# Loading weights over x ahead of a wait, and summing the last tiles between chunks

**Trace summary.** One profiled execution on the slowest core, in us unless ns is written; L12 is line 12 of the kernel. 1 busy time (PEld: TensorE's weight loads), 2 busy tenths in 40 slices (PEclk: granted clock), 3 DMA queues, 4 the chain that ended last, 5 costly groups with the idle time before them and its releaser, 6 DMA issues.

```text
span 1685.8 us, 26594 instructions
## 1 busy us (share of the span) xinstructions
PE 1604.5 (95%) x8010; PEld 1174.7 (70%) x8010; DVE 973.8 (58%) x2829; ACT 624.0 (37%) x1299; POOL 1048.3 (62%) x1085
## 2 busy tenths in 40 slices
PE   5589999999799999999999999999999999999995
PEld 3445555555488888888999999888888555555553
DVE  7875553663344444445555677666666346666665
ACT  5522222222244444444444444444444222222220
POOL 4327777777777777772000776676664477777771
PEclk9699999999899999999999999999999999999998
DMA  5897434338789999997655999999998644444341
GB/s 182 302 338 249 145 143 142 124 132 309 296 289 295 298 292 298 292 300 225 179 179 177 279 298 280 297 293 295 292 290 275 197 124 126 131 116 119 113 116 50
DMA packets 262095, 374.11 MB, mean 222 GB/s; under 512 B 29858, under 2 KB 226498, under 8 KB 261700
## 3 DMA queue, kind: packets, MB, share of 16 engines
q1 hardware_dynamic: 204452, 220.28, 41.8%
q0 software_dynamic: 49152, 142.67, 25.6%
q10 hardware_dynamic: 8352, 9.47, 1.6%
HBM read 188.01 MB, written 184.29 MB: 221 GB/s over the span
## 4 chain that ended last, share of the span: by engine, by line
PE 69%; POOL 15%; DVE 8%; issue 5%; DMA 1%; ACT 1%; SPq 1%; DVEq 0%; POOLq 0%
PE ps L1599 30%; POOL sorted_rows L664 15%; PE ps L1615 14%; PE ps L1496 10%; PE ps L1587 7%; PE ps L1513 6%; DVE big L1250 1%; DVE bn L863 1%; PE ps L1488 1%; DMA big<-in_x 1%; PE ps L1454 1%; DVE xe L1250 1%; DMA parts<-arena 0%; PE ps L1478 0%; PE ps L1470 0%
## 5 line engine op out<-in xcount | busy, mean ns | idle before, releaser
L675 POOL DMA_INDIRECT xe<-results,slots x384 | 384.3, 1001 | 328.8 <-DMA results<-arena 181.1
L1599 PE MATMUL ps<-arena 128*128 128x128 f32 (+1 forms) x2928 | 545.1, 334 | 7.8 <-DVE arena L1346 7.1
L1599 PEld LDWEIGHTS ps<-arena 128*128 128x128 f32 x2928 | 431.9, 191 | 96.5 <-ACT arena L815 61.0
L1346 DVE COPY arena<-big 128x512 f32 x366 | 154.7, 444 | 327.4 <-PE ps L1599 292.4
L664 POOL DMA_INDIRECT sorted_rows<-big,slots x256 | 254.8, 995 | 107.0 <-issue 77.7
L664 POOL DMA_INDIRECT sorted_rows<-xe,slots x256 | 248.6, 971 | 78.0 <-issue 78.0
L1496 PE MATMUL ps<-arena,w 128*128 128x512 f32 x640 | 289.5, 595 | 1.2 <-issue 1.2
L1615 PE MATMUL ps<-big,arena 128*128 x1088 | 280.0, 380 | 0.3 <-DVE arena L1354 0.3
L761 ACT ACTIVATE arena<-ps 128x512 f32<-128x512 f32 (+1 forms) x128 | 76.3, 596 | 482.9 <-PE ps L1496 435.9
L820 ACT ACTIVATE arena<-ps 128x256 f32<-128x256 f32 x272 | 104.2, 383 | 366.3 <-PE ps L1599 366.3
L1225 DVE TENSOR_TENSOR arena<-arena,ps 128x512 f32<-128x512 f32 x112 | 76.9, 687 | 253.8 <-ACT arena L761 246.1
(11 more groups left out here) (206 smaller groups left out, 1293.5 us busy)
## 6 DMA issues: line engine op xcount, KB each, us to landing
arena<-sorted_rows SPq DMA_DIRECT2D x272, 288.0 KB, 3.8
results<-arena SPq DMA_DIRECT2D x272, 256.0 KB, 3.9
big<-in_x SPq DMA_DIRECT2D x32, 512.0 KB, 5.2
sorted_rows<-big SPq DMA_DIRECT2D x1, 13536.0 KB, 62.8
sorted_rows<-big ACTq DMA_DIRECT2D x1, 9216.0 KB, 43.6
xe<-results,slots POOLq DMA_INDIRECT x384, 4.3
out<-xe SPq DMA_DIRECT2D x48, 128.0 KB, 4.7
big<-in_wexp SPq DMA_DIRECT2D x1, 5632.0 KB, 18.7
```

Of the source, the lines that this page charges most:

```text
L675: pool.indirect_dma_start(out=gathered_at[place(i)][:, k, :], out_offset=None, in_=results[0:(FIRST_HALF if half == 0 else NTILE) * P, :], ...
L1346: last = nc.vector.tensor_copy(wgu[n % 2][:, s, :], big[:, ds(at_w, 4 * INNER)])
L1599: last = mm(ps[:, 2 + n % 2, (2 * u + s) * P:(2 * u + end) * P], wgu[n % 2][:, s, at_w:at_w + INNER], rT[n % 2][:, (2 * c + s) * P:(2 * c ...
```

**Old kernel.**

| what | value |
|---|---|
| time, median of 3 (range) | 1688.78 us (1688.38 to 1689.52) |
| the profiled execution, its time | 1687.59 us |
| its span | 1685.8 us |
| TensorE busy | 1604.5 us (95%) |
| VectorE busy | 973.8 us (58%) |
| GpSimd busy | 1048.3 us (62%) |
| scatter to landing, shortest / median / longest | 2.4 / 3.3 / 15.6 us |
| last gather (GpSimd, L675) is issued | at 1652.95 us |
| DMA share, 430 to 436, 436 to 449 and 456.0 to 463.3 us | 0.99, 0.32 and 1.04 |

**Computes.**

```python
xn = _layernorm(x)
x = x + _L0_attn_ref(xn, ...) + _L0_ffn_ref(xn, ...)

# _L0_attn_ref: a state-space scan, then a gated FFN (688 hidden)
u = rmsnorm(x) * ssm_norm_w;  Bu = u @ B_w.T          # 64 states
h_t = sigmoid(log_lambda) * h_{t-1} + Bu_t            # over 512 steps
x = x + h @ C_w.T + D_skip * u
z = rmsnorm(x) * ffn_norm_w
return x + (silu(z @ w1.T) * (z @ w3.T)) @ w2.T

# _L0_ffn_ref: 32 experts (inner 128), 8 for each row, and a shared expert
combine = top-8 weights of sigmoid(h @ gate_w.T), 4 of 8 groups allowed
g = silu(einsum('th,eih->tei', h, w_gate));  u = einsum('th,eih->tei', h, w_up)
routed = einsum('tei,ehi->th', g * u * combine[:, :, None], w_down)
return routed + silu(h @ sh_gate.T) * (h @ sh_up.T) @ sh_down.T
```

**Modification.** SyncE issues the load of weights over x's first quarter and the store of group 8's sums as soon as that x has been read (`x_used` at 9), ahead of the last two pieces over the rows; before, both came after the wait for the whole scatter and two row loads. The pieces over the rows are 16 of two tiles (288 KB), before 8 of four (576 KB), so the semaphores of the scatter are 16 for each half also. In the last group VectorE sums tiles 60, 61 and 62 after its chunks 2, 4 and 6; before, all four own tiles were summed after the last chunk.

```diff
-    PIECES = 8
+    PIECES = 16
     PIECE = HT // PIECES
...
             for j in range(PIECES - 2):
                 load_wexp_over_rows(j)
             load_wexp(AT_X + GT * D, AT_ROWS)
-            load_wexp_over_rows(PIECES - 2)
             sp.wait_ge(xT_ready, FIRST + 1)
             sp.dma_start(kept_xT, xT.rearrange("p c n -> p (c n)")).then_inc(xT_stored, 16)
+            sp.wait_ge(x_used, FIRST + 1)
+            load_wexp(AT_X, AT_X + GT * D)
+            sp.dma_start(group_rows(parts, FIRST), part_early[FIRST % 2]).then_inc(part_kept, 16)
+            load_wexp_over_rows(PIECES - 2)
             load_wexp_over_rows(PIECES - 1)
             sp.wait_ge(xT_stored, 16)
             sp.wait_ge(hs_ready, FIRST + 1)
             scattered_all(sp, 0)
             for n in range(2):
                 load_rows(n)
-            sp.wait_ge(x_used, FIRST + 1)
-            load_wexp(AT_X, AT_X + GT * D)
-            sp.dma_start(group_rows(parts, FIRST), part_early[FIRST % 2]).then_inc(part_kept, 16)
             sp.wait_ge(y_ready, FIRST + 1)
...
                 tiles = range((GROUPS - 1) * GT, NT)
-                for i in tiles:
-                    combine(i)
+                combine(NT - 1)
                 dve.wait_ge(down_done, CH * GROUPS)
...
                     elif s % 2 == 1 and g > FIRST:
                         combine((g - 1) * GT + s // 2)
+                    elif s in (2, 4, 6) and g == GROUPS - 1:
+                        combine(g * GT + s // 2 - 1)
```

**After the run.** The kernel now needs 0.93% less time.

The kernel took 1672.91 us (median of four runs, 1671.34 to 1674.91) against 1688.58 us before (1688.16 to 1689.52): 15.7 us less, a ratio of 0.9907 with a 95% interval of 0.989 to 0.9924. The profiled execution took 1671.34 us, the quickest of the four, and its span is 1669.3 us. TensorE's work is unchanged (1602.6 us busy, before 1604.5); what went is time in which it waited.

What follows compares the result with a forecast made beforehand. The prediction took TensorE to be held by a DMA at the expert pass's start and VectorE to work alone at the end: 1688.8 - 6.0 - 8.6 = 1674.2 us, range 1671.8 to 1677.5.

Steps and rivals of the forecast that it cites:

- 6.0 us at the start of the expert pass: Start of the expert pass: with both transfers ahead of the scatter's end, the first expert matmul starts about 6 us earlier.
- 8.6 us at the end: Kernel's end: putting three of the last four sums into gaps of the last group's chunks keeps 8.6 of 8.7 us.
- the last landing ahead of the first weights: Expert pass start: the store of sums, issued at 452.05, lands 8.28 us later; VectorE copies the first weights about 2.4 us after.
- room for both transfers before the scatter's end: Between 436 and 449 us the DMA share is 0.32, so two 512 KB transfers can land before the scatter ends.
- The step that failed: Behind the scatter a half-size piece is left, expected by about 454; VectorE's copy by 457, the rows' PSUM copy likewise.
- the passes after it: Behind the first expert matmul: the passes are TensorE's and move with its start, about 6 us earlier.
- three sums of 2.9 us leave the end: Last group: three sums go into chunk gaps; only the third is tight, ready at 1666.55 against 1666.43.
- The feared wait for gathers: Last group, in the slower case: the sums' gathers come late and hold the products, which returns the 8.6 us.
- The way to a slower time: Early transfers delay the last scatter's landing to 15.6 us, rows and matmul come 6 us later, gathers come late: 1695 us.

**Why the prediction was right.**

The kernel was forecast at 1674.2 us (1671.8 to 1677.5), 14.6 us faster by two terms, 6.0 us at the start of the expert pass and 8.6 us at the end; it took 1672.91 us, 15.7 us faster.

**The main cause.** The change takes two waits off the path, each shown by itself. Before, SyncE issued a 512 KB load of weights and a 512 KB store of sums only after it had waited for the scatter's end, though neither depends on the scatter; VectorE could not copy the first weights until both had landed, and TensorE stood still. Moved ahead of that wait and nothing else changed, they made the kernel 6.1 us faster (1682.30 us against 1688.42), and the first expert matmul came 9.77 us behind the last scatter's issue in place of 15.98. With the whole change TensorE waits 0.75 us in front of that matmul, before 7.11. At the end VectorE summed the last group's four tiles after everything else; with three of them moved between the chunks and nothing else changed, the kernel was 8.9 us faster (1679.56 us). The parts are independent: 6.1 + 8.9 = 15.0 us, and the whole change gave 15.7, within the spread of the runs.

**The start: right size, one reason in it wrong.** The forecast read the store of sums as the last landing ahead of the first weights, and saw room for both transfers before the scatter's end. Both hold: issued at 436.30 and 436.67 us they landed in 4.0 and 5.3 us. The step that failed is that the weight piece of half the size counts, with VectorE's copy of weights ready only at the same time as the rows' copy out of PSUM. The forecast had both at 457 us, 9.7 us behind the last scatter; the rows' copy ended 9.8 us behind it, VectorE's first copies 7.5 us. With the smaller pieces alone the kernel took 1689.43 us (ratio 1.0003, 0.9994 to 1.0013), and with the move but the old pieces the first expert matmul came 9.77 us behind the last scatter, with both 9.86. In the trace after, VectorE began its first copy at 453.06 us, while the rows' copy out of PSUM began at 455.56: the rows set the start, and the weights have time to spare. With the move and the old pieces VectorE began at 456.46 us and the rows' copy at 457.18, so even then the rows came last.

VectorE's timeline after, TensorE's after, and TensorE's first expert matmul before:

```profile
453.06 0.80 DVE L1347 COPY arena<-big 128x512 f32 x2 [3.55 <-issue]
454.39 0.29 DVE L1377 COPY wcol<-arena 128x1 f32 x2 [0.53 <-DMA arena<-sorted_rows]
```

```profile
454.38 1.09 PE L1588 MATMUL ps<-ident,arena 128*128 128x128 f32 x4 [6.20 <-DMA arena<-sorted_rows]
456.21 3.38 PE L1600 MATMUL ps<-arena 128*128 128x256 f32 x8 [0.75 <-ACT arena L815]
```

```profile
463.33 3.75 PE L1599 MATMUL ps<-arena 128*128 128x256 f32 x8 [7.11 <-DVE arena L1346]
```

VectorE's first copies of weights are through before the rows are transposed. TensorE's transposes wait for the row load, and its first expert matmul for ScalarE's copy of the rows, not for VectorE.

The gain could also have been claimed for one of the two transfers. It belongs to the pair. With the store alone put back the kernel took 1678.97 us, and the store held the start, 14.53 us behind the last scatter's issue; with the load alone put back it took 1678.17 us, and the load held it, at 13.50 us. The chain of waits before named only the store, as it landed last; the load, issued at 451.44 us, landed 6.7 us later at 458.1 us, some 2 us ahead of the store (460.33).

The Trainium skill, in "DMA: Bandwidth & Descriptors", section "Queues, rings and completion order", says that each DMA engine consumes descriptors in the order of the ring. The traces agree as far as they go, since the same two transfers landed in 4.0 and 5.3 us ahead of the last two pieces and in 6.7 and 8.28 us behind the last piece and the row loads, and the store, issued early without the load ahead of it, in 2.9 us. Sharing of the same bandwidth would give much the same, and no run tells the two apart. Its section "Rules for kernel authors" advises to issue a DMA early and to wait for it late. The 6.1 us of the move alone are a case of that.

**What lies behind the start moved along.** The forecast took the passes after it for TensorE's own. From the first expert matmul to the last chunk's product it was 1203.10 us before, 1202.40 after, and 1203.28 with the move alone: the earlier start was kept to the end. The 0.70 us lie in TensorE's first work, and the granted clock goes with them: the first matmuls took 3.38 us (clock 0.58) for 3.75 (0.50), and the transposes behind them 0.45 us (1.00) for 0.87. With the move alone they took 3.78 and 0.87, so it is not the move; whether it is the run or the whole change, one trace of each does not show.

**The end: right.** The forecast was that three sums of 2.9 us leave the end, less about 0.1 us by which the third one delays the last chunk's product. In the trace after, the third sum ends at 1658.58 us, ScalarE's input is there at 1658.52, and the product starts at 1658.61, 0.09 us behind that input; before, it started 0.03 us behind it. The stretch from that product on is 8.71 us shorter, 6.58 us for 15.29. The feared wait for gathers, holding products in VectorE's order, did not come: no sum in the last group was held by one.

**The way to a slower time came only in part.** The forecast named as the strongest risk that the early transfers delay the last scatter's landing. Scatters issued beside them did land later: of those issued from 436 to 446.9 us the slowest took 5.5 us, before 2.9, and with the move alone 6.3. But both transfers were down by 442 us, and the last scatter was issued at 446.35: it landed in 2.44 us, before in 2.43. The start was spared by those 4 us, as far as these traces go, and not because the transfers ran beside the scatters at no cost.

**What to carry to other kernels.**

A queue that is issued in program order turns every wait in it into a wait of all that stands behind; move ahead of the wait whatever doesn't depend on it, and look at what the waiting engine needs in all, not only at what landed last. Where two landings are 2 us apart, taking away the last one alone is worth little more than that (here 2.5 us), and taking away both is worth all of the time down to the next (here 6 us, down to the row load). An engine that works alone after the last product is paid in full, so put its work into gaps of the last group, if its inputs are there and the gap is as long as the work: here 2.86 us of sum and 0.69 us of product fit between products 5.1 to 5.2 us apart, and delayed the last one, about 3.5 us behind, by under 0.1 us.

**What the runs showed of the hardware that had not been expected.**

TensorE's clock after a wait cost a different amount from trace to trace. In three traces of three kernels, in which TensorE has the same work in the same order, it was at half (0.50, the 1.2 GHz level) during the transposes ahead of the expert pass or its first matmuls, after TensorE had stood idle for 4.9 to 6.2 us. With the load alone put back, two rounds of expert matmuls ran at that level (3.75 and 3.78 us); the granted clock there was 0.50 up to 470.2 us and 0.90 after it. With the store alone put back only the first did (3.75 us, then 1.99 us, clock 0.99). With the whole change the clock rose within the first round (3.38 us, 0.58). From the first expert matmul to the last chunk's product that made 1205.43, 1203.39 and 1202.40 us in these three traces: about 3 us between the longest and the shortest for the same work, of which 2.8 us lie in the first two rounds and the transposes behind them. The idle time right ahead of the first round differed too (4.43, 4.25 and 0.75 us), and with one trace of each kernel it is not shown whether the kernel or the run made the difference.

The windows view of the kernel with the load put back (window us; length; busy time of PE, PEld, DVE, ACT and POOL with instructions; granted clock, DMA share, GB/s):

```profile
461.40:465.16 3.76, 3.75 (x9) 2.94 (x10) 0.45 (x3) 0.00 (x0) 2.85 (x4) 0.50 1.04 397
465.16:466.70 1.54, 0.86 (x5) 0.46 (x3) 0.88 (x4) 0.98 (x2) 1.11 (x2) 0.50 0.53 186
466.70:470.20 3.50, 3.49 (x8) 2.75 (x9) 0.00 (x0) 0.00 (x0) 2.71 (x3) 0.50 0.92 292
470.20:473.00 2.80, 2.80 (x15) 2.32 (x14) 1.42 (x5) 1.46 (x3) 2.08 (x3) 0.90 0.42 135
```

The clock stays at half through both rounds before it rises. This goes far to explain why that kernel ended 1.3 us later than the one with only the end changed in the profiled executions (spans of 1677.5 and 1676.2 us), though its start came 2.47 us sooner behind the scatter: its last scatter was 1.63 us later, and the stretch from the first expert matmul to the last chunk's product 2.1 us longer. By the medians of all runs it was the quicker of the two (1678.17 and 1679.56 us, ratios 0.994 and 0.9949).
